# Attention masks of S and T side by side, and an fp32 row-tiled first feed-forward product

## The diff under test

For each pair of an S and a T chunk the two masks are now issued one behind the other, and then both chunks' scores. A mask is one product of 64 rows by 128 columns of weights (two identity matrices side by side) in place of two of 128 rows by 64 columns; S takes the upper 64 rows of the array and T the lower 64. In the feed-forward part P is made by full-width weights (G repeated four times), so that its 32 rows stand on all four groups of 32 partitions; it stays in fp32, and each of the four products of a unit uses one group of rows and V1 as loaded. The splitting and stacking of P and V1 is gone. The P products, the copies of the last O and OnT, the order of the units and the banks (five for the first product) are changed with it. The diff, cut:

```diff
...
 RING = 8
-UNITS = ((0, 0, 2 * SEQ), (1, 0, 2 * SEQ), (3, 0, SEQ), (2, 0, 2 * SEQ), (3, SEQ, 2 * SEQ))
+UNITS = ((0, 0, 2 * SEQ), (1, 0, 2 * SEQ), (2, 0, 2 * SEQ), (3, 0, SEQ), (3, SEQ, 2 * SEQ))
+P_READY = (1, 2, 5, 4, 6)
+UP_BANKS = 5
 SLOTS = 4
 S0_AT = 6
...
-cb = sb("cb", [128, 128 + 2 * BLK], bf16)
+cb = sb("cb", [128, 256 + 2 * BLK], bf16)
...
+twice_b = cb[:, 128 + 2 * BLK:256 + 2 * BLK]
...
-G = sb("G", [128, B * RANK])
+G = sb("G", [128, B * 4 * RANK])
...
-Prest = sb("Prest", [128, 512])
...
+Prep = [sb(f"Prep{j}", [128, 512]) for j in range(4)]
+idle = sb("idle", [128, 512], bf16)
...
+up_banks = (bank[0], bank[3], bank[1], bank[2], bank[5])
 def ff_ps(n):
-    return last_ps[(CH + n) % 3]
+    return up_banks[n % UP_BANKS]
...
-    def split_v1():
...
-    split_v1()
...
     def fold_base():
...
-        nc.scalar.activation(G[:, :], M_ps[0][:, 0:B * RANK], ACT.Copy).then_inc(g_taken, 1)
+        nc.scalar.activation(G[:, :].rearrange("p (b f r) -> p b f r", f=NF, r=RANK),
+                             M_ps[0][:, 0:B * RANK].rearrange("p (b o r) -> p b o r", o=1, r=RANK)
+                             .broadcast_to([128, B, NF, RANK]), ACT.Copy).then_inc(g_taken, 1)
...
     def take_max(i, h):
...
-    take_o(B - 1)
-
-    def late_q(u):
-        j, c0, c1 = UNITS[u]
-        act.wait_ge(q_done, u + 1)
-        act.wait_ge(y_done, u - 1)
-        nc.scalar.activation(Q4[u % 2][:, 0:c1 - c0], O_ps[u % 2][:, 0:c1 - c0], ACT.Copy)\
-            .then_inc(q_taken[u % 2], 1)
...
-            if (u, f) == (1, 0):
...
+
+    act.wait_ge(q_done, 5)
+    act.wait_ge(y_done, 3)
+    nc.scalar.activation(Q4[0][:, 0:SEQ], O_ps[0][:, 0:SEQ], ACT.Copy).then_inc(q_taken[0], 1)
...
 def _(dve):
...
-
...
     def weigh_lora():
...
-    def split_p(rows, cols, n, products):
+    def take_p(src, j, c0, c1, products):
...
-        nc.vector.tensor_scalar(Pparts[rows, 0, cols], S_ps[0][rows, cols], pbias[rows, 0:1], None, ALU.add)\
...
+        nc.vector.tensor_scalar(Prep[j][:, c0:c1], src, pbias[:, 0:1], None, ALU.add).then_inc(p_taken, 1)
+
+    def take_last_o():
+
+        dve.wait_ge(pv_done, pv_count(B - 1, 1))
+        for h in range(2):
+            nc.vector.tensor_copy(OS[h][:, :], O_ps[h][:, 0:SEQ]).then_inc(o_taken[h], 1)
+
+    def take_last_ont():
+
+        dve.wait_ge(ont_done, B)
+        nc.vector.tensor_copy(OnT[:, :], M_ps[0][:, 0:SEQ]).then_inc(ont_taken, 1)
     def take_q(u):
...
-        nc.vector.tensor_copy(Q4[u % 2][:, 0:c1 - c0], O_ps[u % 2][:, 0:c1 - c0])\
-            .then_inc(q_taken[u % 2], 1)
+        nc.vector.tensor_copy(Q4[u % 2][:, 0:c1 - c0], O_ps[0][:, 0:c1 - c0]).then_inc(q_taken[u % 2], 1)
     def finish(u):
...
-            in0=M_ps[1 - u % 2][:, 0:c1 - c0].rearrange("p (q s) -> p q s", s=SEQ), scalar=F("b2"),
+            in0=M_ps[1][:, 0:c1 - c0].rearrange("p (q s) -> p q s", s=SEQ), scalar=F("b2"),
...
-    split_p(slice(0, 128), slice(0, SEQ), 0, 1)
+    take_p(S_ps[0][:, :], 0, 0, 2 * SEQ, 1)
...
-    split_p(slice(0, 64), slice(SEQ, 2 * SEQ), 1, 1)
-    stack_p(0, 2)
-    stack_v1()
+    take_p(S_ps[0][:, :], 1, 0, 2 * SEQ, 2)
+    take_p(S_ps[0][:, 0:SEQ], 2, 0, SEQ, 3)
+    take_p(S_ps[0][:, SEQ:2 * SEQ], 3, 0, SEQ, 3)
...
-    stack_p(1, 2)
-    split_p(slice(64, 96), slice(SEQ, 2 * SEQ), 2, 2)
+    take_p(M_ps[0][:, 0:SEQ], 2, SEQ, 2 * SEQ, 4)
+    take_last_o()
...
-    stack_p(2, 2)
-    stack_p(3, 3)
+    take_last_ont()
+    take_q(0)
...
-    take_q(0)
-    split_p(slice(96, 128), slice(SEQ, 2 * SEQ), 3, 3)
-    stack_p(4, 4)
+    take_p(M_ps[0][:, 0:SEQ], 3, SEQ, 2 * SEQ, 5)
...
-    for u in range(1, 5):
+    finish(1)
+    take_q(3)
+    for u in range(2, 5):
...
         nc.tensor.matmul(M_ps[0][:, B * RANK:B * RANK + 1], F("u1")[:, 0:128], F("b_base"),
                          start=True, stop=True).then_inc(g_done, 1)
-    def scores(ps, stationary, moving, rows, h, c, low):
+    def masks(ps, c, low, half):
         js = pairs_of(c)
         mask = mask_up if low else mask_lo
         d0, d1 = diagonal_of(low, c)
         view = ps[:, :].rearrange("p (j s) -> p j s", j=len(js))
         wide = (d1 - d0) // BLK
-        for f in range(2):
-            nc.tensor.matmul(view[f * BLK:(f + 1) * BLK, :, d0:d1].rearrange("p j (w s) -> p j w s", w=wide),
-                             ident_b[:, f * BLK:(f + 1) * BLK],
-                             mask.rearrange("p (j w s) -> p j w s", j=1, w=1)
-                             .broadcast_to([128, len(js), wide, BLK]),
-                             start=True, stop=False, skip_group_check=True)
+        rows = slice(half * BLK, (half + 1) * BLK)
+        nc.tensor.matmul(view[:, :, d0:d1].rearrange("p j (w s) -> p j w s", w=wide), twice_b[rows, :],
+                         mask[rows, :].rearrange("p (j w s) -> p j w s", j=1, w=1)
+                         .broadcast_to([BLK, len(js), wide, BLK]),
+                         start=True, stop=False, skip_group_check=True)
+
+    def scores(ps, stationary, moving, rows, h, c, low):
+
+        js = pairs_of(c)
+        view = ps[:, :].rearrange("p (j s) -> p j s", j=len(js))
         for n, j in enumerate(js):
             for blk, col, r0, width in blocks_of(low, c):
                 for f in range(2):
...
                                             start=False, stop=(j == js[-1]), skip_group_check=True)
         return last
-    def s_chunk(at):
+    def s_mask(at):
+
+        if at == 0:
+            pe.wait_ge(cb_in, 16)
+        if at >= 2:
+            pe.wait_ge(max_done, at - 1)
+        masks(S_ps[at % 2], at % DIR_CH, at % CH < DIR_CH, 0)
+
+    def s_scores(at):
+
         i, n = at // CH, at % CH
         h, c = n // DIR_CH, n % DIR_CH
         if at == 0:
-            pe.wait_ge(cb_in, 16)
             pe.wait_ge(first_in, LOADS * 16)
         elif i == 0 and n == DIR_CH or i >= 1 and n == 0:
             pe.wait_ge(qk_in[i % SETS], LOADS * 16 * (i // SETS + 1))
         if n == 0 and i < SETS:
             pe.wait_ge(const_in[i], 2 * 16)
-        if at >= 2:
-            pe.wait_ge(max_done, at - 1)
         scores(S_ps[at % 2], QS[i % SETS], KS[i % SETS], R_MAXROW, h, c, h == 0).then_inc(s_done, 1)
+
+    def s_chunk(at):
+
+        s_mask(at)
+        s_scores(at)
     def s_early(k, c):
         if k >= S0_AT:
             s_chunk(SLOTS * (k - S0_AT) + c)
-    def t_chunk(i, n):
+    def t_bank(i, n):
+
+        return last_ps[n % 3] if i == B - 1 and n >= 2 else T_ps[n % 2]
+
+    def t_mask(i, n):
+
+        free = CH * i + n - 1
+        if i == B - 1 and n >= 2:
+            free = free - 1 if n > 2 else 0
+        if free >= 1:
+            pe.wait_ge(exp_done, free)
+        masks(t_bank(i, n), n % DIR_CH, n >= DIR_CH, 1)
+
+    def t_scores(i, n):
+
         h, c = n // DIR_CH, n % DIR_CH
-        at = CH * i + n
-        ps, free = T_ps[n % 2], at - 1
-        if i == B - 1 and n >= 2:
-            ps, free = last_ps[n % 3], at - 2 if n > 2 else 0
         if c == 0:
             pe.wait_ge(mrow_in[h], 32 * (i + 1))
-        if free >= 1:
-            pe.wait_ge(exp_done, free)
-        scores(ps, KS[i % SETS], QS[i % SETS], R_ALL, h, c, h == 1).then_inc(t_done, 1)
+        scores(t_bank(i, n), KS[i % SETS], QS[i % SETS], R_ALL, h, c, h == 1).then_inc(t_done, 1)
+
+    def t_chunk(i, n):
+
+        t_mask(i, n)
+        t_scores(i, n)
     def pv(i, h):
...
     turn_max(0, 1)
     for i in range(B - 1):
         for n in range(CH):
-            if LEAD + CH * i + n < CH * B:
-                s_chunk(LEAD + CH * i + n)
-            t_chunk(i, n)
+            ahead = LEAD + CH * i + n
+            if ahead < CH * B:
+                s_mask(ahead)
+            t_mask(i, n)
+            if ahead < CH * B:
+                s_scores(ahead)
+            t_scores(i, n)
             if i >= 1 and n == 1:
                 pv(i - 1, 1)
             if i == 0 and n == 2:
...
-    def low_rank(b):
-        j, q = b % 4, b // 4
-        return nc.tensor.matmul(S_ps[0][32 * j:32 * j + 32, q * SEQ:(q + 1) * SEQ],
-                                G[:, b * RANK:(b + 1) * RANK], x1[:, b * SEQ:(b + 1) * SEQ],
-                                start=(q == 0), stop=True, skip_group_check=True)
+    def low_rank(b, out):
+
+        return nc.tensor.matmul(out, G[:, b * 128:(b + 1) * 128], x1[:, b * SEQ:(b + 1) * SEQ],
+                                start=True, stop=True)
     def ff_up(u, f0, f1):
+
...
-        pe.wait_ge(stack_done, u + 1)
+        pe.wait_ge(p_taken, P_READY[u])
...
-            if n < 3:
-                pe.wait_ge(exp_done, CH * B - 2 + n)
+            if n == 0:
+                pe.wait_ge(p_taken, 4)
+            elif n < 4:
+                pe.wait_ge(exp_done, CH * B - 3 + n)
+            elif n == 4:
+                pe.wait_ge(o_taken[1], B)
...
-                pe.wait_ge(gelu_done, n - 2)
-            for w in (v1_first, v1_second):
-                last = nc.tensor.matmul(ff_ps(n)[:, 0:c1 - c0], w[:, f * 128:(f + 1) * 128],
```

(77 more changed lines are left out.)

## The computation

```python
e = argmax(cond_8)                                  # one expert per sequence
c = (silu(x @ W_up[e].T + b_up[e]) * (x @ W_gate[e].T + b_gate[e])) @ W_down[e].T + b_down[e]
q, k, v = heads(c @ Wq + bq), heads(c @ Wk + bk), heads(c @ Wv + bv)   # 16 heads of 8
# first 8 heads: ALiBi bias and nothing after the query; last 8: nothing before it
attn = softmax(q @ k.T / sqrt(8) + alibi_bias_with_mask)
x = x + (attn @ v) @ Wf + bf
t = x @ W_base.T + b_base + 2 * lora(x, cond_8)     # low-rank weights mixed by cond_8
H = gelu((t @ U1) @ V1 + b1)                        # 128 -> 32 -> 512
return x + (H @ U2) @ V2 + b2                       # 512 -> 32 -> 128
```

## Where the time went without the edit

| | before |
|---|---|
| median of 3 runs | 165.69 us (164.99 to 168.22) |
| profiled execution, its own time | 163.91 us |
| span of that execution | 161.8 us |
| TensorE matmul busy | 152.2 us (94%), 2830 instructions |
| VectorE busy | 104.7 us (65%) |
| ScalarE busy | 96.5 us (60%) |
| GpSimd busy | 28.9 us (18%) |
| granted TensorE clock | 1.0 of full speed |

### One profiled run, no edit

One profiled execution on the slowest core, in us unless ns is written; L12 is line 12 of the kernel. 1 busy time (PEld: TensorE's weight loads), 2 busy tenths in 40 slices (PEclk: granted clock), 3 DMA queues, 4 the chain that ended last, 5 costly groups with the idle time before them and its releaser, 6 DMA issues.

```text
span 161.8 us, 6618 instructions
## 1 busy us (share of the span) xinstructions
PE 152.2 (94%) x2830; PEld 111.0 (69%) x2830; DVE 104.7 (65%) x261; ACT 96.5 (60%) x206; POOL 28.9 (18%) x49
## 2 busy tenths in 40 slices
PE   6989999999888999999999999999999998899991
PEld 2468788776758788788878878787887666443330
DVE  0064444578878676686777768678776359867641
ACT  3237777757575565485467548556654764696650
POOL 6002555532355901001001010010010000000000
PEclk9999999999999999999999999999999999999999
DMA  4889677897776652343335423432000000000033
GB/s 153 264 255 310 133 219 235 246 319 212 208 163 210 197 166 67 105 133 116 109 83 150 120 51 136 129 91 91 4 6 6 1 5 4 0 0 4 13 121 127
DMA packets 12272, 20.07 MB, mean 124 GB/s; under 512 B 1924, under 2 KB 9348, under 8 KB 11172
## 3 DMA queue, kind: packets, MB, share of 16 engines
q1 hardware_dynamic: 11956, 18.41, 38.7%
q10 hardware_dynamic: 288, 1.25, 2.6%
HBM read 15.33 MB, written 4.19 MB: 121 GB/s over the span
## 4 chain that ended last, share of the span: by engine, by line
PE 78%; DVE 7%; DMA 6%; ACT 2%; SPq 2%; issue 2%; POOL 1%
PE bank L794 19%; PE bank L847 13%; PE bank L785 10%; PE bank L718 5%; PE bank L955 4%; PE bank L739 4%; PE bank L729 4%; DMA QS<-mrows 3%; PE bank L884 3%; PE bank L968 3%; PE bank L977 2%; PE bank L758 2%; PE bank L872 2%; DMA wexp<-in_wexp_dram 2%; DVE mx L575 2%; PE bank L749 2%
## 5 line engine op out<-in xcount | busy, mean ns | idle before, releaser
L575 DVE TENSOR_REDUCE mx<-bank 128x2 f32<-128x384 f32 (+2 forms) x112 | 54.9, 532 | 21.6 <-PE bank L794 21.6
L459 ACT ACTIVATE PB<-bank 128x512 f32<-128x512 f32 x80 | 46.2, 603 | 36.0 <-PE bank L794 35.6
L785 PE MATMUL bank<-cb 128*64 128x256 bf16 (+1 forms) x320 | 42.2, 260 | 2.1 <-DVE mx L575 1.3
L794 PE MATMUL bank<-KS,QS 78*64 78x128 bf16 (+3 forms) x512 | 31.1, 233 | 0.0
L794 PE MATMUL bank<-QS,KS 80*64 80x128 bf16 (+3 forms) x512 | 30.8, 232 | 0.0
L785 PEld LDWEIGHTS bank<-cb 128*64 128x64 bf16 x320 | 17.9, 108 | 11.9 <-issue 7.1
L847 PE MATMUL bank<-PB,vaug 64*32 64x192 f32 (+3 forms) x1024 | 23.6, 301 | 0.2 <-ACT PB L459 0.2
L794 PEld LDWEIGHTS bank<-QS,KS 80*64 80x64 bf16 x512 | 21.9, 110 | 0.0
L794 PEld LDWEIGHTS bank<-KS,QS 78*64 78x64 bf16 x512 | 21.9, 110 | 0.0
L847 PEld LDWEIGHTS bank<-PB,vaug 64*32 64x32 f32 x1024 | 17.4, 106 | 5.7 <-issue 3.7
L527 DVE SCALAR_TENSOR_TENSOR silu_up<-bank,wexp,sig_up 128x256 f32<-128x256 f32 x16 | 7.0, 478 | 12.5 <-ACT sig_up L385 12.5
(11 more groups left out here) (86 smaller groups left out, 186.5 us busy)
## 6 DMA issues: line engine op xcount, KB each, us to landing
KS<-stage_qk SPq DMA_DIRECT2D x7, 576.0 KB
QS<-stage_qk SPq DMA_DIRECT2D x21, 192.0 KB
stage_qk<-parts SPq DMA_DIRECT2D x8, 384.0 KB, 6.2
wexp<-in_wexp_dram SPq DMA_DIRECT2D x7, 386.5 KB, 4.1
out_dram<-Y SPq DMA_DIRECT2D x3, 256.0 KB, 2.5
pf<-in_pf_dram ACTq DMA_DIRECT2D x1, 711.0 KB, 7.1
KS<-stage_qk SPq DMA_DIRECT2D x2, 288.0 KB
QS<-stage_qk SPq DMA_DIRECT2D x6, 96.0 KB
```

Source lines behind the costliest of these rows:

```text
L459: nc.scalar.activation(PB[at % RING][:, :], src[:, :], ACT.Exp).then_inc(exp_done, 1)
L575: last = nc.vector.tensor_reduce(mx[i % 2][:, h, js.start:js.stop, blk], src[:, :, col:col + width], AX.X, ALU.max)
L785: nc.tensor.matmul(view[f * BLK:(f + 1) * BLK, :, d0:d1].rearrange("p j (w s) -> p j w s", w=wide), ident_b[:, f * BLK:(f + 1) * BLK], mas ...
L794: last = nc.tensor.matmul(view[f * BLK:(f + 1) * BLK, n, col:col + width], stationary[0:rows, head, blk * BLK:(blk + 1) * BLK], moving[0:r ...
```

## Timing with the edit

New time over old: 1.079, so slower.

The changed kernel takes 178.75 us (median of 4 executions, 178.05 to 180.56), against 166.42 us before: 1.079 times as long, 95% interval 1.065 to 1.092. Its profiled execution took 180.56 us with a span of 178.3 us, 16.5 us more than the 161.8 us of before. Ratios are taken over the executions within 1.5% of their kernel's fastest, medians over all.

A forecast was written before the change was run, and what follows sets the result against it. It took TensorE's order of work, nearly never idle, as the main loop's limit, and the tail as the larger term: 165.7 - 1.0 (masks) - 4.0 (tail) = 160.7 us, range 157.0 to 164.8.

The forecast's parts named there:

- share one slot: Main loop: the S and T masks of a pair share one mask slot, 68 paired chunks; saves at most 4.5 us.
- The early T mask: Main loop: T mask before S scores needs the exponential of two chunks earlier, 0.10 us slack; only 1.0 us gained.
- The tail: Feed-forward tail: VectorE's splitting goes, gelus start near 140.0 with about 2 us of waits; end 152.7, 4.0 us sooner.
- The strongest counter-case: Main loop: exponential wait costs 0.11 us more in all 68 pairs (7.5 us), tail gives back 4.0: 169.2 us.

## Afterwards

### Why the prediction was wrong

The forecast was 160.7 us, faster; it measured 178.75 us, slower by 7.9%. The main cause is that the new masks give TensorE's array another shape (64 rows by 128 columns of weights) than the scores that stand before and behind them (78 or 80 rows by 64 columns; the old masks, 128 by 64, stood among them without such a cost). At every change of shape the next product starts about 0.10 us later: scores to masks 0.32 us where 0.22 us had been, masks to scores 0.21 us where one mask of 256 columns had taken 0.11 us. With the masks' shape alone put back, the span fell from 178.3 to 165.6 us; with the number of switches doubled at the same number of products, a sequence of the main loop grew from 12.33 to 15.20 us. The Trainium skill, page "TensorEngine Tiling (Array Packing)", section "Key Properties", says "Mode switching requires drain: Changing tiling mode (not just tile) drains the TensorE"; the traces agree that a switch costs, 0.10 us each way, which the page does not give.

What fills the 0.10 us was not tested. In the kernel before, the weights of the next scores were loaded 0.06 to 0.11 us ahead of them, while the mask still ran; in the changed kernel the load starts with the scores, once the masks are through. One load takes 0.09 to 0.11 us, so that a load no longer hidden would be enough, and the traces do not tell it from an array that has to empty.

Point by point:

- The S mask and the T mask were to share one slot, which saves at most 4.5 us. They do share it: the two masks of a pair take 0.21 us, and a single mask of this shape and 256 columns also takes 0.21 us. But this is the step that failed: the sum took the slot's price, 0.11 us, from masks that had the scores' shape, and put the change of shape at nothing. A pair went from 0.62 to 0.78 us in place of getting shorter, and a single chunk pays the same change of shape with nothing to share.
- The early T mask was to wait for the exponential, so that only 1.0 us is gained. Such a wait exists, but it is small: with the old mask shape in the new order a sequence takes 11.67 us, in the old order 11.33 us. VectorE's maximum, which the S mask waits for, has a part in it that the prediction did not count. In the changed kernel neither was felt: in a pair of its main loop the exponential had ended 0.07 us and the maximum 0.21 us before the masks came.
- The tail was to end 4.0 us sooner, as VectorE's splitting goes and the gelus start behind the table load and wait only about 2 us. This failed as well: with the new tail alone the kernel took 1.005 times as long (0.992 to 1.018). The splitting did go, and counted from the start of the same product with V the first gelu came 0.6 us sooner. But the gelus then waited 4.8 us for their products (3.3 us before) and ended only 0.3 us sooner, and behind them the end took 6.3 us in place of 5.1 us, 0.93 us of it in a wait for the single bank of the products with V2. TensorE had more to do than was thought: the P products of full width cost 3.2 us for the first six sequences where 1.0 us had been, and the first unit, cut into three pieces, cost 3.2 us. The prediction had left the first out of its sum and had not seen that a piece of one or two of the four row groups costs as much as all four.
- The strongest counter-case was put at 169.2 us, by 0.11 us more of waiting for the exponential in every pair. That the size was near (a pair of the main loop grew by 0.16 us, by 0.10 us on average over a sequence) is luck; the mechanism was another.
- The clock was not in the sum. In the profiled execution it was 0.50 from about 54 to 65 us, which cost 4.3 us: the same work took 11.18 us at a granted clock of 0.54 and 6.91 us at 1.00.

So the 16.5 us of span are, by differences of single profiles: 1.9 us for the new tail (163.7 us with it alone, 161.8 us before), 1.9 us for the new order of masks and scores (165.6 us with the old shape of the masks, less 163.7 us), and 12.7 us between the old and the new shape of the masks (178.3 - 165.6). The clock's 4.3 us are among the last and leave 8.4 us. But an execution of the changed kernel at full clock had a span of 171.8 us, which leaves 6.2 us for the shape and 6.5 us for the clock, and the new masks and their order put alone into the kernel before cost 8.5 us, or 6.6 us without the order's 1.9 us. So the switches cost 6 to 8 us and the lower clock 4 to 6.5 us. Single executions of one kernel differ by a microsecond or two, so the two small terms are not sure.

Left open is what brings the lower clock. Seven of eight executions of the changed kernel had it, and all four with twice the switches. But the number of switches alone does not decide it: with the old mask shape put back two of four executions had 0.97, the kernel before also had some at 0.965 to 0.99, and the new masks in the kernel before, with about as many switches as the change, kept 0.997 or more in three of four. Waits alone do not decide it either: TensorE had waited 1.13 us for a copy and 1.07 us for a load in the 7 us before the clock fell, but with twice the switches it fell at the same place with no wait above 0.24 us in its main loop and the 25 us before.

### What to carry to other kernels

Before packing a small matmul onto fewer rows or columns of the array, look at the shapes of the matmuls around it: a change of shape cost 0.10 us in and 0.10 us out here, each as much as a whole mask of 256 columns, and two products of the neighbours' shape were cheaper than one of another. Group products of one shape, and issue all pieces of a row-tiled set together: one or two of the four cost the time of four (1.05 and 1.07 us). When TensorE is busy in the profile, compare the starts of its instructions, since the time lost at the switches and to the clock stood in its busy time here (16.6 us more, with 160 products fewer).

### What was not expected of the hardware

- The cost is not one of row groups alone: 128x64 to 64x128 and 128x64 to 128x128, the two changes that were tried, both took 0.10 us more than a step without a change; the output projection followed by a mask of its own shape took 0.53 us, by one of another 0.63 us.
- Row groups did work at the same time: four fp32 products of 32 rows and 512 columns took 1.07 us, one or two of them 1.05 to 1.06 us.
- The granted clock fell to 0.50, the lower of the two levels, and stayed there in stretches in which TensorE was recorded as busy throughout (8.00 of 8.00 us from 56 to 64 us, with twice the switches).
